# Second routed rows copied by GpSimd, tile by tile between the scatters of a block, instead of by ScalarE in one block copy

**Profiler page.** How to read it: one execution, slowest core, us unless ns; L and a number is a source line. 1 busy time by engine, 2 the same in 40 slices (tenths; PEclk the granted TensorE clock), 3 DMA queues, 4 the chain that set the end, 5 groups by cost and what they waited for, 6 DMA issues and landing times.

```text
span 503.9 us, 7947 instructions
## 1 busy us (share of the span) xinstructions
PE 442.1 (88%) x2774; PEld 305.8 (61%) x2774; DVE 292.5 (58%) x702; ACT 231.9 (46%) x359; POOL 259.5 (51%) x329
## 2 busy tenths in 40 slices
PE   7889697869797999999999999888877989999970
PEld 6444344325587787887976333334445978888860
DVE  5879778998440111424586999899984201211264
ACT  4767654433230333323047989878764014224220
POOL 5989573899757945455432000010747623455460
PEclk9989877787798999999999999999999799999995
DMA  5456670992179322124424344440001121221266
GB/s 136 147 188 213 203 197 22 318 311 81 45 231 314 110 75 62 53 79 169 156 81 98 96 100 99 101 170 0 28 27 49 44 79 46 70 67 53 85 222 206
DMA packets 50327, 60.87 MB, mean 121 GB/s; under 512 B 7152, under 2 KB 29296, under 8 KB 50288
## 3 DMA queue, kind: packets, MB, share of 16 engines
q1 hardware_dynamic: 42672, 47.50, 32.2%
q0 software_dynamic: 4608, 8.47, 5.1%
q10 hardware_dynamic: 3008, 4.40, 2.7%
HBM read 29.78 MB, written 25.31 MB: 109 GB/s over the span
## 4 chain that ended last, share of the span: by engine, by line
PE 50%; DVE 10%; issue 6%; ACT 5%; POOL 4%; DMA 3%; POOLq 0%; DVEq 0%; ACTq 0%
PE ps L1300 42%; PE ps L1304 6%; DVE feat L1224 4%; POOL slots_x L485 2%; PE ps L1446 2%; ACT rows_x L681 2%; DMA slots_x<-rows_x,put_at 1%; POOL read L476 1%; ACT expo L839 1%; ACT xnT L580 1%; DVE stats L987 1%; DMA last_got<-chosen_y 1%; POOL decay L467 1%; DMA xe<-slots_x 1%; DVE xres L1251 1%
## 5 line engine op out<-in xcount | busy, mean ns | idle before, releaser
L537 POOL DMA_INDIRECT chosen_y<-ye,y_to x80 | 78.6, 982 | 79.4 <-DVE ye L1170 43.5
L711 ACT ACTIVATE hT<-ps 128x640 f32<-128x640 f32 x64 | 45.1, 704 | 86.6 <-PE ps L1300 86.6
L1304 PE MATMUL ps<-ident 128*128 128x128 f32 x584 | 74.8, 290 | 5.8 <-DMA slots_x<-rows_x,put_at 3.8
L485 POOL DMA_INDIRECT slots_x<-rows_x,put_at x64 | 62.8, 981 | 32.1 <-issue 17.5
L1224 DVE SCALAR_TENSOR_TENSOR feat<-expo,ps 128x1024 f32<-128x1024 f32 x64 | 76.4, 1217 | 2.4 <-ACT expo L839 2.0
L839 ACT ACTIVATE expo<-ps,minus_one 128x1024 f32<-128x1024 f32 x64 | 70.4, 1116 | 12.4 <-PE ps L1300 8.4
L1304 PEld LDWEIGHTS ps<-ident 128*128 128x128 f32 x584 | 71.2, 151 | 7.7 <-DMA slots_x<-rows_x,put_at 4.2
L1300 PE MATMUL ps<-cproj_sb,hT 128*128 128x128 f32 x640 | 74.6, 275 | 0.3
L1300 PEld LDWEIGHTS ps<-cproj_sb,hT 128*128 128x128 f32 x640 | 73.0, 192 | 0.9 <-ACT hT L711 0.6
L1300 PE MATMUL ps<-xeT,cfc_sb 128*128 128x320 f32 x256 | 71.7, 433 | 2.1 <-DVE xeT L1135 2.1
L1135 DVE COPY xeT<-ps 128x640 f32<-128x640 f32 x16 | 13.2, 825 | 95.7 <-PE ps L1446 95.7
(11 more groups left out here) (229 smaller groups left out, 605.7 us busy)
## 6 DMA issues: line engine op xcount, KB each, us to landing
chosen_y<-empty_rows SPq DMA_DIRECT2D x32, 256.0 KB, 4.6
decay<-k_rows SPq DMA_DIRECT2D x30, 256.0 KB, 5.0
stk<-part SPq DMA_DIRECT2D x96, 64.0 KB, 2.0
slots_x<-empty_rows SPq DMA_DIRECT2D x16, 325.0 KB, 5.8
xe<-slots_x SPq DMA_DIRECT2D x16, 325.0 KB, 2.9
cfc_sb<-in_L_ffn_c_fc SPq DMA_DIRECT2D x2, 2048.0 KB, 9.2
got<-chosen_y SPq DMA_DIRECT2D x8, 256.0 KB, 4.4
got<-chosen_y ACTq DMA_DIRECT2D x8, 256.0 KB, 5.2
```

What stands on the lines that cost most here:

```text
L485: pool.indirect_dma_start(out=slots_x[k], out_offset=bass.IndirectOffsetOnAxis(ap=put_at[:, c, kk, t:t + 1], axis=0), in_=rows_x[:, kk * N ...
L537: pool.indirect_dma_start(out=chosen_y[k], out_offset=bass.IndirectOffsetOnAxis(ap=y_to[:, b, i:i + 1], axis=0), in_=ye[:, b, i * D:(i + 1 ...
L711: act.activation(hT[:, b, f, :].rearrange("p (a n) -> p a n", a=2), ps[:, 2 + 2 * (f % 2):4 + 2 * (f % 2), 0:HALF], ACT.Gelu).then_inc(h_r ...
L1304: pe.transpose(ps[:, bank, 0:P], ident[:], ident[:])
```

**Old kernel.**

- time, median of 3 runs: 508.6 us (504.37 to 510.44)
- the profiled execution: its time, its span: 505.67 us, 503.9 us
- busy: PE, DVE, ACT, POOL: 88%, 58%, 46%, 51% of the span
- scatters (L485, POOL): 64, 62.8 us, 981 ns each
- chain that ended last, by engine: PE 50%, DVE 10%, issue 6%, ACT 5%, POOL 4%, DMA 3%
- block copies of second rows (L580 `rows_x<-rows_x`, ACT): 8, median 624 ns
- `feat` products (L1224, DVE): 64, 76.4 us; idle ahead of them 2.4 us, 2.0 of it for ACT's `expo`

**Computes.**

```python
x = x + _L0_attn_a_ref(_layernorm(x), Wq, Wk, Wv, Wbeta, Wg, Wout, ln_g, ln_b)
x = x + _L0_ffn_ref(_layernorm(x), w_g, c_fc, c_proj)      # first routed layer
x = x + _L0_attn_b_ref(_layernorm(x), W_qkv, proj, W_out, b_out)
x = x + _L0_ffn_ref(_layernorm(x), w_g, c_fc, c_proj)      # second routed layer

def _L0_ffn_ref(x, w_g, c_fc, c_proj):                     # T = 2048, cap = 640
    logits = xt @ w_g
    top_v, top_i = jax.lax.top_k(logits, 2)
    ...                                                    # rank of each choice in its expert, weight
    exp_batches = jnp.einsum('tec,td->ecd', sec_mask, xt)  # each token's row, put in two experts' slots
    h = gelu(jnp.einsum('ecd,edf->ecf', exp_batches, c_fc))
    exp_out = jnp.einsum('ecf,efd->ecd', h, c_proj)
    out = cb_weight.reshape(T, -1) @ exp_out.reshape(-1, d)
```

**Change tried.** For blocks 1 and 2 of the first routed layer and 0 to 2 of the second, ScalarE's block copy is left out. GpSimd copies one tile (128x128), waits for its own copy to be done, scatters the tile's second choice, then its first choice, and goes on to the next tile. Block 0 of the first layer and block 3 of both keep ScalarE's copy and the old order of scatters.

```diff
+        pool_rows = sem("pool_rows")
...
+        by_pool = lambda k, c: c < NB - 1 and (k or c)
+        act_made = lambda k, c: (1 if c == 0 else 2) if k == 0 else 3
+        pool_made = lambda k, c, t: (NB - 2) * TB * k + TB * (c - 1 + k) + t + 1
...
                 if n == 0:
                     pool.wait_ge(index_ready, k * NB + c + 1)
-                    pool.wait_ge(rows_made, k * NB + c + 1)
+                    if not by_pool(k, c):
+                        pool.wait_ge(rows_made, act_made(k, c))
...
+            def second_row(k, c, t):
+                n = 4 if k else 2
+                pool.wait_ge(ln_out[n], tiles_past(n) + TB * c + t + 1)
+                pool.tensor_copy(rows_x[:, NT + TB * c + t, 0:D], rows_x[:, TB * c + t, 0:D]).then_inc(pool_rows, 1)
+                pool.wait_ge(pool_rows, pool_made(k, c, t))
+
+            def put_block(k, c):
+                if by_pool(k, c):
+                    for t in range(TB):
+                        second_row(k, c, t)
+                        scatter(k, c, t)
+                        scatter(k, c, TB + t)
+                else:
+                    for j in range(2 * TB):
+                        scatter(k, c, j)
...
                 for c in range(NB):
-                    for j in range(2 * TB):
-                        if k == 0 and HD * c + 24 + PUTS[j][0] < NSTEP:
-                            continue
-                        scatter(k, c, j)
+                    if k or c:
+                        put_block(k, c)
...
                 if b is not None:
-                    second_rows(2, b)
+                    if not by_pool(0, b):
+                        second_rows(2, b)
...
                     turned_rows(4, ROUTE_AT[n], pair_of(n).start)
-                    second_rows(4, ROUTE_AT[n])
...
             turned_rows(4, NB - 2, 0)
-            second_rows(4, NB - 2)
```

**Estimate beforehand.** Block 3's chain bounds each attention layer's end; copies of 3.2 to 4.0 us and 2.8 to 3.5 us fit GpSimd's waits, leaving 0 to 0.2 us on the path: no change, 508.0 us, 8 times in 10 between 504.0 and 511.5.

**After the run.** New time over old: 1.0106, so slower.

The kernel became slower by about one per cent: 510.41 us median (507.31 to 518.18, 22 runs), against 505.01 us (501.53 to 510.44, 22 runs) for the kernel before beside it; ratio 1.0106, 95% interval 1.0079 to 1.0133. That is 5.40 us between the medians. All ratios in this document compare fast runs alone, leaving out those in which the same kernel took over 1.5% longer than its fastest, so that a ratio need not be the quotient of the medians beside it.

A forecast was written before the change was run, and what follows sets the result against it.

The forecast's parts named there:

- the place: End of each attention layer: block 3's chain sets it; scatters of blocks 1 and 2 lie beside it while GpSimd finishes in time.
- The spare time: GpSimd's waits ahead of block 3: 4.50 us in the first layer; 4.03 us in the second, about 0.6 us of it issue.
- the copy: One 128x128 copy added on GpSimd for each tile, estimated at 0.35 to 0.45 us.
- the gap ahead of a scatter, about 0.3 us, stands either way: On GpSimd, the gap before a scatter stays about 0.3 us, so each tile costs some 0.4 to 0.5 us more.
- The strongest way to the other side: On GpSimd, copy with wait costs 0.8 us a tile; fifteen copies overrun both waits by some 2 us each: 513 us.
- What ScalarE gave back: ScalarE's queue loses five copies of about 0.5 us; VectorE idles only 2.0 us for its exponentials in the second attention layer.
- the 0.5 us that had been hoped for: In the second attention layer, where VectorE is the full engine, perhaps 0.5 us comes back.
- the copies slow VectorE's products: GpSimd's copies beside VectorE's products may take away as much as the 0.5 us that perhaps comes back.

**Why the prediction was wrong.**

**The outcome.** The forecast was no change, 508.0 us, beside 508.6 us measured until then; on 22 runs each the kernel went from 505.01 to 510.41 us, ratio 1.0106. That 510.41 us lies inside the forecast 504.0 to 511.5 us is luck: the kernel before had come out 3.6 us faster. The cause is GpSimd's wait for its own copy in every tile: copy and wait add 0.79 us to the tile, where the room held about 0.5 us (4.2 us for the eight tiles of the first layer, 3.4 us for seven in the second). Block 3's scatters, on which the experts wait, started 2.05 us late in the first layer and 2.53 us in the second. With the same copies put together, so that a block waits once, the loss was gone (ratio 0.9995); with the wait kept and the copy replaced by a 0.13 us memset, a ratio of 1.0060 remained.

**What was right: the place.** The prediction said that the path to the experts goes through block 3's slots, that blocks 1 and 2 lie beside it, and that they cost nothing until GpSimd's spare time is used up. The spare time was read rightly too: 4.2 us in the first layer (scatters of block 2 over at 147.77 us, 0.30 us of issue, block 3's at 152.27), and about 3.4 us in the second.

**What was nearly right: the copy.** It was put at 0.35 to 0.45 us, from a 128x128 addition of 0.45 us. It took 0.31 us, a little under.

**The step that failed: "the gap ahead of a scatter, about 0.3 us, stands either way".** Behind a scatter the gap is 0.30 us; behind a wait that is still open when GpSimd comes to it, it is 0.78 us. The chain of waits of the changed kernel shows what fills it (start, length, what the time is put down to; POOLq is GpSimd's sequencer, issue is time in which the engine waits for nothing that the profile shows). First a copy and the scatter that waits for it, then a scatter that waits for nothing:

```profile
398.10 0.31 POOL rows_x L498
398.41 0.02 issue
398.44 0.03 POOLq L490
398.47 0.49 issue
398.96 0.03 POOLq L490
398.99 0.20 issue
399.18 0.63 POOL slots_x L490
399.81 0.04 issue
399.85 0.03 POOLq L490
399.88 0.49 issue
400.37 0.03 POOLq L490
400.40 0.07 issue
400.47 0.45 POOL slots_x L490
```

After the wait 0.77 us of issue pass before the scatter runs. For the scatter without a wait the same pieces begin at 399.81 us, while the scatter ahead runs until 400.16 us, and 0.30 us is what is left to see. So a tile costs 0.31 us for the copy and 0.48 us for issue no longer hidden: 0.79 us. With the copy moved one scatter earlier, so that the scatter right behind it need not wait, the gap behind it fell to 0.17 us: copy and gap took 0.48 us in place of a gap of 0.30 us, 0.18 us more.

The Trainium skill, Perfetto Trace Analysis, section "DMA Instruction — SWDGE (GPSIMD)", gives the order of such an instruction: it stands in the wait queue until its semaphores are met, then moves to the processors that write the descriptors, and the profile's record ends with the last descriptor and not with the data. The trace agrees with the order: the pieces above stand between the wait and the scatter's run, and the last scatter of the changed kernel's second layer, 0.97 us in the record, landed 2.32 us after its start.

**The number was in the trace of before.** There `put_at` of block 3 ended at 151.49 us, and the scatter that waited for it started at 152.27: 0.78 us from release to start. The prediction took 0.30 us from scatters that wait for nothing, and used it for scatters that wait.

**The sum with the right term.** First layer: eight tiles at 0.79 us are 6.3 us, less 4.2 us of room, 2.1 us; measured 2.05. Second: seven at 0.79 us are 5.5 us, less 3.4 us, 2.1 us; measured 2.53, since block 3's slots came 0.44 us sooner behind block 1's first scatter than before (22.62 against 23.06 us).

**The last part of the loss goes with TensorE's clock.** In the first layer the path does not run through all eight scatters of block 3: TensorE goes on when the fourth, the last second choice, has landed, runs 54 multiplications of a constant tile that the kernel puts there to keep TensorE's clock up, and begins the transposes right behind them, without a wait. There the delay grows from 2.05 us at the first scatter to 2.86 us at the experts: 0.24 us in the landing (4.92 us from the start of the fourth scatter, 4.68 before) and 0.56 us in the 54 multiplications, 8.27 us against 7.71. TensorE had idled 5.31 us ahead of them, 3.00 us before. TensorE in windows of 2 us (busy time and count, granted clock, share and rate of the DMA engines), kernel before:

```profile
161.00:163.00 2.00, 2.00 (x10) 0.50 0.99 284
163.00:165.00 2.00, 2.00 (x16) 0.72 0.95 280
165.00:167.00 2.00, 2.00 (x21) 1.00 0.54 154
```

and changed kernel:

```profile
161.00:163.00 2.00, 1.03 (x5) 0.50 0.97 278
163.00:165.00 2.00, 2.00 (x11) 0.50 0.95 286
165.00:167.00 2.00, 2.00 (x14) 0.64 0.01 2
```

The clock is granted at half speed (1.2 GHz) when the multiplications begin, and is back at full speed (2.4 GHz) about 2 us later than before. That more idling ahead of them is the reason was not tested by itself, but the other traces agree: in five of them the 54 multiplications took 7.45 to 7.78 us behind 2.77 to 3.52 us of idling, and in the kernel with a second wait in each tile 8.32 us behind 8.55 us. In the second layer no such term appears: the 2.53 us at the scatter are 2.53 us at the transposes.

**The strongest way to the other side came true.** The prediction named it, a tile at 0.8 us and both waits overrun by some 2 us each, and priced it at 513 us, 4.4 us over the 508.6 us measured until then; 5.40 us was measured, with overruns of 2.05 and 2.53 us in the trace. It should have been the main case: a release with its start behind it was there to be read.

**What ScalarE gave back.** Its busy time fell by 2.8 us (231.9 to 229.1), and VectorE still waited 2.0 us for its exponentials. From the experts of the first layer to block 3's slots in the second it took 228.37 us after 228.78 before: the 0.5 us that had been hoped for can't be told from nothing, since two executions of the kernel with the copies together differ by 2.7 us in this stretch (227.36 and 230.03 us). Nor did the copies slow VectorE's products, as the prediction had allowed for: the `feat` products took 76.3 us after 76.4.

**What stays open.** With each copy one scatter earlier block 3 was on time, and yet the ratio was 1.0051 (1.0017 to 1.0085). By that figure about half of the change's loss would lie elsewhere. In that kernel's one trace the stretch between the two routed layers is 3.53 us longer than before, of which 3.05 us fall where nothing that the edit moves or adds is running, 1.60 us of them on twelve multiplications with the granted clock at 0.50 and not 1.00. Against a cost elsewhere stands the ratio of 0.9995 (0.9954 to 1.0037) with the copies put together; but a first timing of that kernel, four runs, had given 1.0184, and that is unexplained. The delays in the two traces, 2.86 and 2.53 us from block 3's slots to the experts, account for the whole loss only as far as single executions can: the spans of the two differ by 4.0 us.

**What to carry to other kernels.**

When work moves to an engine that issues indirect transfers, price the wait and not only the work: take the time from the release to the start of a transfer that waits (0.78 us here) and not the gap between two that follow each other (0.30 us). An engine that waits for its own result just ahead of a transfer pays that each time; with the data of several tiles made at once it paid once, and with each copy one transfer earlier 0.18 us a tile instead of 0.79. Room beside the path is the room of one execution (with the copies of a block together, block 3's slots came 21.36 us behind block 1's first scatter in one execution and 23.10 us in another), and a sum that fills it to within a few tenths of a microsecond is no forecast of "no change".

**What was unexpected of the hardware.**

A 128x128 copy with no wait behind it hides 0.13 us of its own 0.31 us: the copy and a gap of 0.17 us take the place of a gap of 0.30 us, so the copy costs 0.18 us. A wait for a 0.13 us memset costs a scatter as long a gap, 0.78 us, as a wait for a copy or for another engine's result.
